# Cross-attention of two layers split into two offset groups of eight heads, with the softmax shift moved into the score stack by DMA

### Which function is being tuned?

```python
def _L0_xattn_ref(query, key, value, mask, wq, wk, wv, wo, bq, bk, bv, bo):
    q = (query @ wq.T + bq).reshape(B, Tq, HEADS, HEAD_DIM).transpose(0, 2, 1, 3)
    k = (key @ wk.T + bk).reshape(B, Tk, HEADS, HEAD_DIM).transpose(0, 2, 1, 3)
    v = (value @ wv.T + bv).reshape(B, Tk, HEADS, HEAD_DIM).transpose(0, 2, 1, 3)
    scores = jnp.einsum('bhqd,bhkd->bhqk', q, k) * scale
    scores = jnp.clip(scores, -100.0, 100.0)
    scores = jnp.where(mask == 0, -jnp.inf, scores)
    attn = jax.nn.softmax(scores, axis=-1)
    out = jnp.einsum('bhqk,bhkd->bhqd', attn, v)
    return out.transpose(0, 2, 1, 3).reshape(B, Tq, HEADS * HEAD_DIM) @ wo.T + bo
...
    logits = jnp.einsum('bhqd,bhkd->bhqk', q, k) / jnp.sqrt(jnp.asarray(dh, q.dtype))
    neg = (1.0 - mask.astype(q.dtype)) * -1000000000.0
    attn = jax.nn.softmax(logits + neg[:, None, :, :], axis=-1)
    attn = attn * group_prob[:, None, :, :]
    out = jnp.einsum('bhqk,bhkd->bhqd', attn, v)
...
x = x + jnp.tanh(g_xattn[0]) * _L0_xattn_ref(_layernorm(x), ctx_1024, ctx_1024, mask, ...)
x = x + jnp.tanh(g_ffn[0]) * _L0_ffn_ref(_layernorm(x), ...)
x = x + jnp.tanh(g_xattn[1]) * _L1_xattn_ref(_layernorm(x), ctx_1024, ctx_1024, fside, mask, ...)
x = x + jnp.tanh(g_ffn[1]) * _L1_ffn_ref(_layernorm(x), ...)
```

### Which lines change?

In layers 0 and 1 the 16 heads become two groups of eight. A group's four tops are followed by its own shift, and its four second units come after that; those of the second group are done in the next step, beside the tops of the next batch. The shift rows (16 rows per group, transposed) are copied to SBUF and then moved by a DMA into rows 96 to 99 of the query stack, where the key stack holds ones, so that the second score's own matmul adds them; the selector matmuls are gone. In layer 0 the mask matmul is gone too: one VectorE instruction takes the larger of score and a floor and the smaller of that and the mask, and writes to SBUF, where the exponential works in place. The attended rows are turned in the work bank, one tile at a time. The order of instructions within a step is written out anew for each engine and each of the two layers. The masks and the table of probabilities get two buffers. Layer 2 keeps its work.

```diff
...
+FLOOR = 20.0 / SCALE
...
         identb = sb("identb", [P, P], BF16)
...
-        mask_k = sb("mask_k", [P, S], BF16)
-        prob_k = sb("prob_k", [P, S])
+        mask_k = sb("mask_k", [P, 2, S], BF16)
+        prob_k = sb("prob_k", [P, 2, S])
...
+        shift_t = sb("shift_t", [P, 2, S], F32R)
...
+        def tile_of(u):
+            return u % 4 // 2, 2 * (u // 4) + u % 2
...
+            def keys_mask(L, slot, n):
+                pool.wait_ge(mask_loaded.sem, mask_loaded.at(L, n))
+                pool.sem_inc(passed, 1)
+                if L == 0:
+                    pool.wait_ge(clipped.sem, clipped.at(0, n - 2))
+                else:
+                    pool.wait_ge(scores_made.sem, scores_made.at(1, n - 2))
+                pool.sem_inc(passed, 1)
+                pool.tensor_scalar(mask_k[0:S2, slot, :], mask_ti[0:S2, :], MASKED, -MASKED, ALU.mult, ALU.add)\
+                    .then_inc(mask_k_ready.sem, 1)
...
             def exponential(L, m, u):
+                at = probs[0:KQ[L], u % NPR, :]
+                if L == 0:
+                    act.wait_ge(clipped.sem, clipped.at(0, m, u + 1))
+                    act.activation(at, at, ACT.Exp, scale=SCALE).then_inc(probs_ready.sem, 1)
+                    return
                 act.wait_ge(scores_made.sem, scores_made.at(L, m, u + 1))
                 if u >= NPR:
                     act.wait_ge(pv_made.sem, pv_made.at(L, m, u - NPR + 1))
-                act.activation(probs[0:KQ[L], u % NPR, :], score[0:KQ[L], u % 2, :], ACT.Exp, scale=SCALE)\
-                    .then_inc(probs_ready.sem, 1)
+                elif L == 1:
+                    act.wait_ge(pv_made.sem, pv_made.at(1, m - 1, u + NPR + 1))
+                act.activation(at, score[0:KQ[L], u % 2, :], ACT.Exp, scale=SCALE).then_inc(probs_ready.sem, 1)
...
+            def shift_half_turned(L, m, g):
+                act.wait_ge(shift_t_made.sem, shift_t_made.at(L, m, g + 1))
+                act.wait_ge(shift_moved.sem, shift_moved.at(L, m - 1, 16 * (g + 1)))
+                act.activation(shift_t[0:H, g, :], work[0:H, 1, 0:S], ACT.Copy).then_inc(shift_t_ready.sem, 1)
+            def move_half(L, slot, m, g):
+                half = PAIRS // 2
+                act.wait_ge(shift_t_ready.sem, shift_t_ready.at(L, m, g + 1))
+                act.dma_start(q_stack[STACK:SHIFTED, slot, half * g:half * (g + 1)].bitcast(F32),
+                              shift_t[0:H, g, :].bitcast(F32)).then_inc(shift_moved.sem, 16)
...
-            dve.memset(shift_t[:].bitcast(F32), 0.0).then_inc(zeroed, 1)
-            dve.wait_ge(zeroed, 4)
+            dve.wait_ge(zeroed, 3)
+            dve.memset(k_stack[STACK:STACK + 2, :, 0].bitcast(F32), 1.0).then_inc(shift_rows_set, 1)
+            dve.memset(k_stack[STACK:SHIFTED, :, 1].bitcast(F32), 1.0).then_inc(shift_rows_set, 1)
+            dve.wait_ge(shift_rows_set, 2)
+            dve.memset(k_stack[STACK:STACK + 2, :, 1].bitcast(F32), 0.0).then_inc(const_ready, 1)
             dve.memset(vx[:, :, :, :, HD:HD + 1], 1.0).then_inc(const_ready, 1)
             dve.wait_ge(first_in, 16 * len(first))
...
             def maximum(L, m, u):
                 heads, keys = (4, S2) if L < 2 else (2, S)
-                t, j = divmod(u, H // heads)
+                t, j = tile_of(u) if L < 2 else divmod(u, H // heads)
                 dve.wait_ge(tops_made.sem, tops_made.at(L, m, u + 1))
                 dve.tensor_reduce(top[:, t, heads * j:heads * (j + 1)],
...
+            def shift_half(L, m, g):
+                half = slice(PAIRS * g, PAIRS * (g + 1))
+                parts = shift_hl[:, :, H * g:H * (g + 1)].rearrange("p t (a part j) -> p t a part j", a=2, part=2)
+                heads = top2[:, :, half].rearrange("p t (j a) -> p t a j", a=2)
+                dve.wait_ge(tops_read.sem, tops_read.at(L, m, 4 * (g + 1)))
+                if L == 0:
+                    link(dve.tensor_scalar(top2[:, :, half], top[:, :, half], -1.0, FLOOR, ALU.mult, ALU.min))
+                    dve.wait_ge(dve_chain, chain.at())
+                    link(dve.tensor_scalar(top2[:, :, half], top2[:, :, half], -CLIP, None, ALU.max))
                 else:
-                    parts = shift_hl[:].rearrange("p t (a part j) -> p t a part j", a=2, part=2)
-                    high, low = parts[:, :, :, 0], parts[:, :, :, 1]
-                    heads = top2[:].rearrange("p t (j a) -> p t a j", a=2)
-                link(dve.tensor_copy(high, heads))
+                    link(dve.tensor_scalar(top2[:, :, half], top[:, :, half], -1.0, None, ALU.mult))
+                dve.wait_ge(shift_t_made.sem, shift_t_made.at(L, m - 1, g + 1))
                 dve.wait_ge(dve_chain, chain.at())
-                dve.tensor_tensor(low, heads, high.bitcast(F32), ALU.subtract).then_inc(shift_ready.sem, 1)
-            def clip(m, u):
-                dve.wait_ge(raw_made.sem, raw_made.at(0, m, u + 1))
-                dve.tensor_scalar(score[0:S2, u % 2, :], score[0:S2, u % 2, :], CLIP, -CLIP,
-                                  ALU.min, ALU.max).then_inc(clipped.sem, 1)
-            def group(m, u):
+                link(dve.tensor_copy(parts[:, :, :, 0], heads))
+                dve.wait_ge(dve_chain, chain.at())
+                dve.tensor_tensor(parts[:, :, :, 1], heads, parts[:, :, :, 0].bitcast(F32), ALU.subtract)\
+                    .then_inc(shift_ready.sem, 1)
+            def clip(slot, m, u):
+                dve.wait_ge(scores_made.sem, scores_made.at(0, m, u + 1))
+                if u == 0:
+                    dve.wait_ge(mask_k_ready.sem, mask_k_ready.at(0, m))
+                if u >= NPR:
+                    dve.wait_ge(pv_made.sem, pv_made.at(0, m, u - NPR + 1))
+                else:
+                    dve.wait_ge(pv_made.sem, pv_made.at(0, m - 1, u + NPR + 1))
+                dve.scalar_tensor_tensor(probs[0:S2, u % NPR, :].rearrange("p (a q) -> p a q", a=2),
+                                         score[0:S2, u % 2, :].rearrange("p (a q) -> p a q", a=2), FLOOR - CLIP,
+                                         mask_k[0:S2, slot, :].unsqueeze(1).to_broadcast([S2, 2, S]),
+                                         ALU.max, ALU.min).then_inc(clipped.sem, 1)
+            def group(slot, m, u):
                 dve.wait_ge(probs_ready.sem, probs_ready.at(1, m, u + 1))
                 if u == 0:
                     dve.wait_ge(prob_loaded.sem, prob_loaded.at(1, m))
                 if u >= NPR:
                     dve.wait_ge(pv_made.sem, pv_made.at(1, m, u - NPR + 1))
+                else:
+                    dve.wait_ge(pv_made.sem, pv_made.at(1, m - 1, u + NPR + 1))
                 dve.tensor_tensor(probs_g[0:S2, u % NPR, :].rearrange("p (a q) -> p a q", a=2),
                                   probs[0:S2, u % NPR, :].rearrange("p (a q) -> p a q", a=2),
-                                  prob_k[0:S2, :].unsqueeze(1).to_broadcast([S2, 2, S]),
+                                  prob_k[0:S2, slot, :].unsqueeze(1).to_broadcast([S2, 2, S]),
                                   ALU.mult).then_inc(probs_g_ready.sem, 1)
...
+            def first_layer(slot, m, n, l, r, p):
+                if m is not None:
+                    maximum(0, m, 0)
+                    maximum(0, m, 1)
+                    maximum(0, m, 2)
+                if r is not None:
+                    cell_rows(r)
+                if m is not None:
+                    maximum(0, m, 3)
+                if l is not None:
+                    clip(1 - slot, l, 4)
+                if r is not None:
+                    cell_rows_low(r)
+                if m is not None:
+                    shift_half(0, m, 0)
+                if l is not None:
+                    clip(1 - slot, l, 5)
+                if n is not None:
+                    queries_low(0, n)
+                if l is not None:
+                    clip(1 - slot, l, 6)
+                    clip(1 - slot, l, 7)
+                if n is not None:
+                    keys_low(0, n)
+                if p is not None:
+                    stats_of(0, p)
+                if m is not None:
+                    maximum(0, m, 4)
+                    maximum(0, m, 5)
+                    maximum(0, m, 6)
+                    maximum(0, m, 7)
+                if l is not None:
+                    attended(0, l, tiles=(0,))
+                if m is not None:
+                    shift_half(0, m, 1)
+                if l is not None:
+                    attended(0, l, tiles=(1,))
+                if m is not None:
+                    clip(slot, m, 0)
+                    clip(slot, m, 1)
+                    clip(slot, m, 2)
+                if p is not None:
+                    normalised(0, p)
+                if n is not None:
+                    values(0, 1 - slot, n)
+                if l is not None:
+                    add_bias(0, l)
+                    add_rows(0, l)
+                    cell_stats(l)
+                if m is not None:
```

(198 more changed lines are left out.)

480 lines of the change are left out of this document (318 added, 162 removed).

### What did one profiled run look like?

How to read it: one execution, slowest core, us unless ns; L and a number is a source line. 1 busy time by engine, 2 the same in 40 slices (tenths; PEclk the granted TensorE clock), 3 DMA queues, 4 the chain that set the end, 5 groups by cost and what they waited for, 6 DMA issues and landing times.

```text
span 3084.4 us, 62785 instructions
## 1 busy us (share of the span) xinstructions
PE 2758.0 (89%) x19784; PEld 2124.8 (69%) x19784; DVE 2018.7 (65%) x4484; ACT 1267.6 (41%) x2724; POOL 1038.6 (34%) x1176
## 2 busy tenths in 40 slices
PE   3899899899899866999999999499999999999998
PEld 2687787787787764776776776366766676666665
DVE  4656656656656634777777776466666666666665
ACT  1333333333333322343343343155555555555554
POOL 2233433433433324444444442122222222222221
PEclk8999999999999988999999999699999999999999
DMA  5343343343343305566566564354445444444442
GB/s 150 104 107 92 104 108 89 105 110 90 105 109 90 90 21 146 159 162 163 158 162 164 157 163 110 103 107 101 93 103 107 99 96 104 106 96 96 107 106 53
DMA packets 215661, 346.29 MB, mean 112 GB/s; under 512 B 63816, under 2 KB 174576, under 8 KB 203184
## 3 DMA queue, kind: packets, MB, share of 16 engines
q1 hardware_dynamic: 181360, 250.51, 33.8%
q0 software_dynamic: 30288, 92.08, 10.7%
q10 hardware_dynamic: 3952, 2.93, 0.4%
HBM read 219.56 MB, written 124.78 MB: 112 GB/s over the span
## 4 chain that ended last, share of the span: by engine, by line
PE 73%; DVE 13%; issue 8%; DMA 2%; ACT 2%; POOL 2%; SPq 1%; DVEq 0%; ACTq 0%; POOLq 0%
PE score L1124 26%; PE dense L1124 20%; PE work L1124 14%; PE o_ps L1124 10%; DVE top L858 6%; DVE qhl L833 2%; PE work L1136 2%; PE dense L1362 1%; DVE score L885 1%; ACT probs L654 1%; PE work L1254 1%; DVE by_layer L895 1%; DVE xn L825 1%; ACT att_n L720 1%; DMA k_stack<-k_d 1%
## 5 line engine op out<-in xcount | busy, mean ns | idle before, releaser
L654 ACT ACTIVATE probs<-score 120x512 f32<-120x512 f32 (+1 forms) x1024 | 601.6, 599 | 769.6 <-PE score L1124 760.6
L858 DVE TENSOR_REDUCE top<-score 128x4 f32<-128x480 f32 (+1 forms) x1024 | 661.0, 669 | 356.7 <-PE score L1124 348.2
L1124 PE MATMUL score<-k_stack,q_stack 96*128 96x240 f32 (+1 forms) x1536 | 484.1, 389 | 30.8 <-DVE top L858 20.9
L1124 PE MATMUL dense<-parts_w,turned_parts 128*128 128x512 f32 (+1 forms) x1920 | 490.8, 375 | 0.5 <-DVE att L907 0.5
L1124 PE MATMUL score<-q_stack,k_stack 96*120 96x256 f32 (+1 forms) x2048 | 443.6, 304 | 1.0 <-ACT shift_t L668 0.5
L1124 PEld LDWEIGHTS score<-q_stack,k_stack 96*120 96x120 f32 (+1 forms) x2048 | 319.5, 186 | 139.9 <-issue 78.7
L885 DVE TENSOR_SCALAR score<-score 120x512 f32<-120x512 f32 x256 | 175.5, 697 | 328.5 <-PE score L1124 328.5
L1124 PEld LDWEIGHTS score<-k_stack,q_stack 96*128 96x128 f32 x1536 | 297.1, 195 | 106.4 <-DVE top L858 63.8
L1124 PEld LDWEIGHTS dense<-parts_w,turned_parts 128*128 128x128 f32 x1920 | 325.2, 189 | 57.2 <-issue 13.0
L1124 PE MATMUL dense<-turned_parts,parts_w 128*128 128x256 f32 x2304 | 313.6, 286 | 7.5 <-POOL turned_parts L505 7.5
L1124 PE MATMUL score<-shift_t,sel 128*120 128x256 f32 x1024 | 300.5, 375 | 0.0
(11 more groups left out here) (168 smaller groups left out, 4398.7 us busy)
## 6 DMA issues: line engine op xcount, KB each, us to landing
q_d<-qhl SPq DMA_DIRECT2D x192, 256.0 KB, 2.2
q_stack<-q_d SPq DMA_DIRECT2D x96, 512.0 KB, 4.8
q_stack<-q_d SPq DMA_DIRECT2D x96, 256.0 KB, 5.5
k_stack<-k_d SPq DMA_DIRECT2D x192, 128.0 KB, 7.4
k_stack<-k_d SPq DMA_DIRECT2D x384, 60.0 KB, 5.4
x_d<-y SPq DMA_DIRECT2D x64, 256.0 KB, 2.2
x_in<-x_d POOLq DMA_DIRECT2D x64, 256.0 KB, 3.2
x_res<-x_d POOLq DMA_DIRECT2D x64, 256.0 KB, 3.1
```

What stands on the lines that cost most here:

```text
L654: act.activation(probs[0:KQ[L], u % NPR, :], score[0:KQ[L], u % 2, :], ACT.Exp, scale=SCALE)\
L858: dve.tensor_reduce(top[:, t, heads * j:heads * (j + 1)], score[:, u % 2, 0:heads * keys].rearrange("p (h k) -> p h k", h=heads), AX.X, AL ...
L1124: return pe.matmul(dst, lhs, rhs, start=start, stop=stop, skip_group_check=True)
```

### What were the times without the change?

| what | value |
|---|---|
| median of the runs | 3085.02 us |
| profiled execution, its own time | 3086.2 us |
| its span in the profile | 3084.4 us |
| TensorE matmul (PE), busy | 2758.0 us, 89% |
| VectorE (DVE), busy | 2018.7 us, 65% |
| ScalarE (ACT), busy | 1267.6 us, 41% |
| chain that ended last | PE 73%, DVE 13%, issue 8% |
| store of the query parts, issue to landing | 2.2 us |

### Did it help?

Change in run time: -3.4%.

The kernel after takes 2978.91 us (median of 4 runs, 2969.60 to 2997.48) beside 3085.25 us before (4 runs, 3082.95 to 3088.35). The ratio is 0.9662, with a 95% interval from 0.9615 to 0.9710: 106 us less, where 379 had been forecast, and outside the stated range (2620 to 2820 us).

What follows compares the result with a forecast made beforehand. TensorE was taken to bound layers 0 and 1, with VectorE becoming the bound in layer 1 after the change. 3085 less 267 (layer 0) and 112 (layer 1) gave about 2706 us, range 2620 to 2820.

Steps and rivals of the forecast that it cites:

- The price of the removed matmuls: Layers 0 and 1: selector matmuls cost TensorE 4.7 us a step in each; key-mask matmuls 3.2 in layer 0.
- Layer 0: A step falls from 33.1 to 25.0 us, 8.1 saved; over about 33 steps that is 267 us.
- TensorE's share: In layer 0, after the removals and two more transposes, TensorE is left about 22.8 us a step.
- VectorE's forecast: In layer 0 VectorE's 21.4 us a step gains small shift instructions and a dearer clip: about 22.9 us.
- the old waits for maxima and shifts: In layer 0 TensorE's waits of 2.6 us a step are filled with other matmuls by the offset groups.
- Layer 1: Only selector matmuls go; VectorE becomes the bound at about 18.3 us; step 19.8 us, 3.4 saved, 112 us in all.
- The way to slower: In layers 0 and 1 shift's round trip, some 4.5 us, is hidden in neither group: about 3280 us; chance slower 0.06.
- Layer 2: Layer 2 stays as it was, with no saving counted there.

### Why was the prediction wrong?

The main cause: the matmuls that the change takes away were worth 158 us in the old order, less than half of the 379 us that were forecast in all, and the new order of layer 1 put a DMA wait on TensorE's path that cost 57 us. Measured were 106 us. In the traced execution, the fastest of its runs, the parts are 121 us for the removal and 29 for the rest in layer 0, and in layer 1 37 us for the removal less 71 for the rest: 116 us in all.

**The price of the removed matmuls, wrong.** The step that failed first was to read a group's busy time as time of the path: 86.2 us in 608 for the selector matmuls and 58.5 for the mask matmuls, 7.9 us a step in layer 0, and 4.7 us a step for the selectors in layer 1. With the selector matmuls alone taken out, the old kernel became 92 us shorter: 1.7 us a step in layer 0, and 1.2 in layer 1, where another wait took over. With layer 0's mask matmuls alone taken out it became 44 us shorter, 1.5 us a step there. With both out it became 158 us shorter (121.2 in layer 0, or 3.8 us a step, and 36.9 in layer 1), where the forecast's prices give 416 (7.9 and 4.7 us over 33 steps each). Consecutive matmuls overlap, and each is listed with its whole latency: the selector pair listed at 0.59 us and the mask matmul at 0.38 us together delay the next start by 0.46 us, and eight times that is 3.7 us a step. The trace before held the warning: the busy times of all PE groups between 300 and 908 us add up to 766 us in 608 us, and PE as a whole was busy for 557.59. The Trainium skill, in "TensorE: Matmul & The Clock Gate", section "Back-to-back issue gap", says that the spacing of matmuls and not their latency sets the throughput; the trace agrees, with twelve 256-column matmuls in 1.43 us from start to start (0.119 us each) whose group is listed at a mean of 284 ns.

**Layer 0: the right way, the size too large.** A step was forecast to fall from 33.1 to 25.0 us and fell from 32.7 to 27.9. TensorE's share of it was the error: 22.8 us were forecast, and it was busy for 577.55 us in 608, 26.5 us a step. That is 3.5 us less than before, where the forecast took away 7.5. VectorE's forecast of 22.9 us a step held (487.98 us in 608, 22.4). That the offset groups would fill the old waits for maxima and shifts held too: they stood at 2.6 us a step with the same matmuls removed in the old order, and are zero after. But 1.2 us a step of new waits came (16.3 and 10.6 us in 608), for the rows of the recurrent cell and for the recurrence. So the rest of the change gave layer 0 only 29 us beyond the removal. Those waits are not the larger error: in a version whose recurrence worked on 8 of each 256 columns they were gone, and TensorE, with the same work of its own, was busy for 600.40 us in 608 and still needed 25.8 us a step.

**Layer 1: wrong way.** A step was forecast to fall from 23.2 to 19.8 us with VectorE as the bound; it rose from 22.7 to 23.5, and the layer by 33.8 us. VectorE did not bound it: it was busy for 438.77 us in 600, less than before, and with the two faults below mended TensorE was the busier one still (477.87 us in 500, VectorE 410.14). Two things that the change moved ate up the gain of the removal. The context load had come to stand behind a load on GpSimd's list that waits for the end of the step; issued earlier, it gave 57.0 us back in this layer (2910.72 us in all). And both attended tiles went through one work bank, so that the second waited for VectorE to read the first; turned in two banks again, 23.6 us more came back (2890.50 us). With both mended layer 1 is 46.8 us shorter than before the change, close to the 36.9 us that the removal alone gave: the rest of the change, offset groups included, is worth some 10 us there. The forecast weighed engines against each other and did not follow the list of loads, where each issue waits for the one ahead of it.

**The way to slower, off.** It was said that the shift's round trip, some 4.5 us, might show in each group. With the move and its wait left out the kernel took 2975.15 us, 4 us less and inside the spread of the runs: it is hidden.

**Layer 2, right.** It takes 1106.9 us before and 1106.8 us after.

What is left to wait for in layer 0 looks like a loop, from the projected rows over root and recurrence on GpSimd to the gates of the next step. With the recurrence cut to 8 of each 256 columns, which leaves most of the cell's work out, the layer fell by 66.8 us. Three edits that took one wait out of it each (queries made earlier, loads issued later, the normalisation moved to ScalarE) made the time 7 us longer, 2 us longer and no different, and the last two together made it 8 us shorter (2882.39 us); each time another wait came up. Whether the gates can be moved so that the loop no longer holds the step was not tried.

### What carries over to other kernels?

Price a removed matmul by the distance between starts in the timeline, or take it out in a copy, and be warned where the groups' busy times add up to more than the stretch. When an order is written anew, follow each engine's list of DMA issues as closely as its arithmetic: a load is as late as the slowest wait of any load ahead of it on the same list. And take the parts of a large change apart by layer: a gain of 150 us here hid a loss of 34 us that two small edits turned into a gain of 47.

### What did the runs show of the hardware?

VectorE's instructions were slowed beside GpSimd, but not all of them. While GpSimd ran the recurrence, a normalised tile of 128x256 that VectorE reads from SBUF took 1.21 us on average and a 128x16 instruction 0.62 us; in one step of the kernel after, the two tiles lie between 615.95 and 618.26 us and the recurrence between 614.45 and 621.63. The same normalisation of the next input rows, at another time of the step, took 0.41 us in the same kernel. With GpSimd's instructions cut to 8 of 256 columns the first two took 0.41 and 0.18 us. The maxima and the clip, which read scores in PSUM, stayed at 0.65 and 0.68 us, though not all of them fall into that time. The Trainium skill, in "GPSIMD Engine Reference", section "1. Specifications", says that the two engines share SBUF interfaces, with contention where VectorE runs in a two-port mode or has two SBUF inputs; the trace agrees as far as the slow instructions have an SBUF source, and which mode they ran in no run shows.

TensorE's granted clock fell for a while in layer 1 of the kernel after, as the third figure from the right shows here. It is a mean over the 20 us: 1.00 is 2.4 GHz throughout, and 0.91 has a part at the lower level, 1.2 GHz, in it.

```profile
1380.00:1400.00 20.00, 19.09 (x153) 13.25 (x153) 14.60 (x35) 7.87 (x16) 8.10 (x12) 1.00 0.58 135
1400.00:1420.00 20.00, 16.59 (x131) 10.23 (x129) 13.97 (x35) 8.20 (x18) 10.01 (x12) 0.91 0.70 174
1420.00:1440.00 20.00, 17.61 (x124) 12.26 (x120) 12.71 (x28) 6.75 (x14) 7.61 (x9) 0.91 0.49 134
1440.00:1460.00 20.00, 17.00 (x131) 11.94 (x131) 14.40 (x32) 8.83 (x18) 9.66 (x12) 1.00 0.53 140
```

Ahead of the fall TensorE was busy for 19.09 of 20 us at full clock, and it waited for the context in nearly every step of this layer (24 times between 1200 and 1800 us), in stretches at 1.00 too; so what made the clock fall just there is not shown. In the same layer of the kernel without the shift move, which keeps that wait, nine stretches of 20 us between 1100 and 1640 us were below full clock, where the kernel after has these two, and layer 1 took 865.7 us and not 856.4; with the early context load it stayed at 1.00 from 1200 to 1700 us. The runs of the kernel after spread over 28 us, and those with the early load over 2.3 us. In its four runs the mean clock falls as the time rises: 0.971 at 2969.60 us, 0.969 at 2977.61, 0.966 at 2980.21 and 0.963 at 2997.48. That the clock makes the spread is likely and was not shown.
